# First attention of a decoder: quantised K kept as whole numbers in one bf16 part, two heads on row tiles, parts stored once, LoRA and context work placed inside layer norms

### What does this kernel compute?

```python
def fake_quant(x, scale, zero_point):
    q = jnp.clip(round_ste(x / scale + zero_point), 0, 255)
    return (q - zero_point) * scale
def lora_linear(x, w, b, la, lb):
    return x @ w + b + 2.0 * (x @ la @ lb)
...
qkv = lora_linear(layernorm(x), w_attn, b_attn, la_attn, lb_attn)
q, k, v = split into 16 heads of 16 features
k = fake_quant(k, kv_scale, kv_zero_point); v = fake_quant(v, ...)
scores = where(causal, einsum('bhqd,bhkd->bhqk', q, k) / sqrt(16), -inf)
out = softmax(scores) @ v
x = x + lora_linear(out, w_proj, ...)
x = x + cross_attention(layernorm(x), ctx_768)
... four more sublayers (routed attention, biased attention, state space, experts)
```

### What was edited?

K is rounded and clipped to whole numbers from 0 to 255 and stays so: one bf16 part holds it, the zero point is left out, and the scale goes into the scale of the exponential. A score then needs three products, 48 rows per head, and two heads lie on rows 0 to 49 and 64 to 113 of one slot. `quantized_projections` stores three Q parts and one K part once each, and the loads for a pair repeat K three times by broadcast. A chunk of the maxima is now two heads by at most 512 keys; the causal mask of a chunk is added with four matmuls of 64 rows. LoRA's product runs beside the first layer norm (`LoraWeights`), the context's transposes beside the second (`ContextWork`); x arrives in four pieces that the layer norm waits for one by one, and weights are fetched in `setup`. The core of the diff:

```diff
--- before.py
+++ after.py
-def setup(nc, K, x):
+def setup(nc, K, x, fetch):
...
-                for b in range(B):
-                    sp.dma_start(K.X[:, b * TB:(b + 1) * TB, :],
-                                 x[b].rearrange("(t p) d -> p t d", p=P)).then_inc(loaded, 16)
-
+                for g in range(TT // 4):
+                    sp.dma_start(K.X[:, 4 * g:4 * g + 4, :],
+                                 x[4 * g // TB].rearrange("(t p) d -> p t d", p=P)[:, 4 * g % TB:4 * g % TB + 4, :]).then_inc(K.x_loaded[g], 16)
+                for to, source in fetch[0]:
+                    sp.dma_start(to, source).then_inc(fetch[1], 16)
                 sp.wait_ge(zeroed, 1)
                 sp.dma_start(K.rows.rearrange("(t p) d -> p t d", p=P),
                              K.zeros[:].rearrange("p (a d) -> p a d", a=1).to_broadcast([P, NT * RT // P, D])).then_inc(K.rows_zeroed, 16)
-                sp.wait_ge(loaded, 16 * B)
...
+            if arrived is not None and t % 4 == 0:
+                dve.wait_ge(arrived[t // 4], 16)
...
+            side = None if beside is None else beside(st)
...
+class LoraWeights:
+
+
+    def __init__(self, st, K, Wt, la, lb, loaded):
...
+    def on_tensor(self, pe):
+        pe.wait_ge(*self.loaded)
+        for c in range(DC):
+            last = pe.transpose(self.pw[0:HD, 1, c * P:(c + 1) * P], self.la[:, c, :], self.K.ident[:])
+        last.then_inc(self.turned, 1)
+        pe.wait_ge(self.scaled, 1)
+        for n in range(2 * DC):
+            c, h = divmod(n, 2)
+            if n >= 2:
+                pe.wait_ge(self.copied, n - 1)
+            pe.matmul(self.pw[:, n % 2, 0:self.half], self.laT[:, c, :], self.lb[:, h * self.half:(h + 1) * self.half],
+                      start=True, stop=True).then_inc(self.product, 1)
+
+    def on_scalar(self, act):
+        act.wait_ge(self.turned, 1)
+        act.mul(self.laT[:], self.pw[0:HD, 1, 0:D].rearrange("p (c n) -> p c n", c=DC), 2.0).then_inc(self.scaled, 1)
+        for n in range(2 * DC):
+            act.wait_ge(self.product, n + 1)
+            if n >= 2:
+                act.wait_ge(self.merged, n - 1)
+            act.copy(self.part[:, n % 2, :], self.pw[:, n % 2, 0:self.half]).then_inc(self.copied, 1)
+
+    def on_gpsimd(self, pool):
+        for n in range(2 * DC):
+            c, h = divmod(n, 2)
+            w = self.Wt[:, c, h * self.half:(h + 1) * self.half]
+            pool.wait_ge(self.copied, n + 1)
+            pool.tensor_tensor(w, w, self.part[:, n % 2, :], ALU.add).then_inc(self.merged, 1)
...
+def load_quantized(sp, QP, KP, Qs, Ks, g, slots, ld):
+
+    b, hp = divmod(g, NH // 2)
+    for u in range(2):
+        rows, h = slice(u * WD, u * WD + QROWS), 2 * hp + u
+        sp.dma_start(Ks[rows, g % slots, :],
+                     KP[0, h * HD:(h + 1) * HD, b * S:(b + 1) * S].rearrange("(a r) n -> a r n", a=1).to_broadcast([3, HD, S])).then_inc(ld[g % slots], 16)
+        sp.dma_start(Qs[rows, g % slots, :], QP[:, h * HD:(h + 1) * HD, b * S:(b + 1) * S]).then_inc(ld[g % slots], 16)
...
+def quantized_projections(nc, K, name, Wt, QP, KP, V, bias, quant, loaded, kscale, scale, first):
...
+                store(kint, 1, 0, KP[0], kpart)
+                store(qhi, 1, 0, QP[0], qparts[0])
+                store(qmid, 1, 0, QP[1], qparts[1])
+                store(kint, 2, 1, KP[0], kpart)
+                store(qlo[0], 1, 0, QP[2], qparts[2])
+                sp.wait_ge(stored, 16 * 5)
+                sp.wait_ge(ones_done, 2)
+                for g in range(first[2]):
+                    load_quantized(sp, QP, KP, *first[:2], g, *first[2:])
+                store(qhi, 2, 1, QP[0], qparts[0])
+                store(qmid, 2, 1, QP[1], qparts[1])
+                store(qlo[1], 1, 1, QP[2], qparts[2])
...
+                act.wait_ge(*loaded)
+                take(1, 0)
+                take(0, 0)
+                high(0)
+                take(1, 1)
+                middle(0)
+                take(0, 1)
+                high(1)
+                middle(1)
+
+            @block.gpsimd
+            def _(pool):
+                for u in range(2):
+                    pool.memset(first[1][u * WD + 32:(u + 1) * WD, :, :], 1.0).then_inc(ones_done, 1)
+                    pool.wait_ge(ones_done, u + 1)
+                pool.wait_ge(qhi, 1)
+                pool.tensor_tensor(QF[:, 0, :], QF[:, 0, :], qparts[0][:, 0, :], ALU.subtract).then_inc(qr1[0], 1)
+                pool.wait_ge(qmid, 1)
+                pool.tensor_tensor(qparts[2][:, 0, :], QF[:, 0, :], qparts[1][:, 0, :], ALU.subtract).then_inc(qlo[0], 1)
...
+                def whole(c):
+                    y, link = KF[:, c, :], Link(dve, klink)
+                    link.n = 2 * c
+                    dve.wait_ge(ev, (2 * c + 1) * TN)
+                    link(dve.tensor_scalar(y, y, qs[:, 2:3], qs[:, 1:2], ALU.mult, ALU.add))
+                    link(dve.tensor_scalar(y, y, ROUND, ROUND, ALU.add, ALU.subtract))
+                    dve.tensor_scalar(kpart[:, c, :], y, 0.0, 255.0, ALU.max, ALU.min).then_inc(kint, 1)
...
+                dve.wait_ge(*loaded)
+                dve.reciprocal(qs[:, 2:3], qs[:, 0:1]).then_inc(inv, 1)
+                dve.tensor_scalar(kscale[:], qs[:, 0:1], scale, None, ALU.mult).then_inc(inv, 1)
+                dve.wait_ge(inv, 2)
+                whole(0)
+                whole(1)
+                dve.wait_ge(qhi, 2)
+                dve.tensor_tensor(QF[:, 1, :], QF[:, 1, :], qparts[0][:, 1, :], ALU.subtract).then_inc(qr1[1], 1)
+                take_v(0)
+                take_v(1)
+                dve.wait_ge(qmid, 2)
+                dve.tensor_tensor(qparts[2][:, 1, :], QF[:, 1, :], qparts[1][:, 1, :], ALU.subtract).then_inc(qlo[1], 1)
+                link = Link(dve, vlink)
+                for j in range(0, nv, 2):
+                    if j:
+                        take_v(j)
+                        take_v(j + 1)
+                    dve.wait_ge(evv, j + 2)
+                    quantize(link, V[:, 2 * j:2 * j + 4, :])
...
+def causal_attention(nc, K, name, QP, KP, Qs, Ks, slots, ld, V, Y, kscale):
+
+    HP = NH // 2
+    NG = B * HP
+    KT = S // P
+    KR, KX = QROWS, QROWS + 2
...
+    chunks = [(qt, k0, min(N, (qt + 1) * P - k0)) for qt in range(TB) for k0 in range(0, (qt + 1) * P, N)]
+    closing = [sum(c[0] < (half + 1) * QTN for c in chunks) - 1 for half in range(NQ)]
+    steps = [(qh, a) for qh in range(NQ) for a in range(0, (qh + 1) * QTN, 2)]
...
+    ahead = [4, 6, 8, 10, 12, 14]
+    rows_at, outputs_at = {2: (1, 0), 5: (1, 1)}, {1: (-1, 1), 4: (0, 0)}
+    turned_at = {1: (-1, 1), 3: (0, 0)}
...
+                def maxima(lo, hi):
+                    for c in range(lo, hi):
+                        g, i = divmod(c, nk)
+                        qt, k0, kn = chunks[i]
+                        if i == 0:
+                            pe.wait_ge(ld[g % slots], 64 * (g // slots + 1))
+                        if c >= 2:
+                            pe.wait_ge(mx_read, c - 1)
+                        masked = k0 + kn == (qt + 1) * P
+                        for u in range(2):
+                            r = slice(u * WD, u * WD + KR)
+                            last = pe.matmul(SM[:, c % 2, u, 0:kn], Qs[r, g % slots, qt * P:(qt + 1) * P],
+                                             Ks[r, g % slots, k0:k0 + kn], start=True, stop=True)
+                        if masked:
+                            for x in range(2):
+                                for u in range(2):
+                                    r = slice(u * WD, (u + 1) * WD)
+                                    which, mask = (K.identb[r, :], K.cmask[r, :]) if u == x else (K.cross[r, u, :], K.cross[r, 2 + u, :])
+                                    last = pe.matmul(SM[:, c % 2, u, kn - P:kn], which, mask,
+                                                     start=False, stop=True, skip_group_check=True)
+                        last.then_inc(mx_ready, 1)
...
+                    k = a + j
+                    c0 = visible(qh, k)
+                    r = slice(u * WD, u * WD + KX)
+                    last = pe.matmul(ST[:, u, c0:N], Ks[r, g % slots, k * P:(k + 1) * P],
+                                     Qs[r, g % slots, qh * N + c0:(qh + 1) * N], start=True, stop=True)
+                    last.then_inc(st_ready, 1)
...
+                        act.activation(Pr[:, s % 2, u, j, c0:N], ST[:, u, c0:N], ACT.Exp,
+                                       scale=kscale[:, 0:1]).then_inc(exp_done, 1)
...
+                def maxima(lo, hi):
+                    for c in range(lo, hi):
+                        g, i = divmod(c, nk)
+                        qt, k0, kn = chunks[i]
+                        dve.wait_ge(mx_ready, c + 1)
+                        dve.tensor_reduce(mx[:, g % 2, qt, k0 // N, :], SM[:, c % 2, :, 0:kn], AX.X, ALU.max).then_inc(mx_read, 1)
+                        if i in closing:
+                            half = closing.index(i)
```

(141 more changed lines are left out.)

310 lines of the change are left out of this document (303 added, 7 removed).

### What does the profiler show before the change?

The page is one execution under the profiler, slowest core; times in us unless marked ns, Lnnn a source line. Parts: engine busy times, 40 slices in busy tenths (PEclk is TensorE's granted clock), DMA queues, the critical chain, the costliest instruction groups (busy, mean ns, idle before and its releaser), DMA issues. The chain is left out here.

```text
span 3018.5 us, 37236 instructions
## 1 busy us (share of the span) xinstructions
PE 2120.8 (70%) x13401; PEld 1081.7 (36%) x13405; DVE 1727.6 (57%) x3122; ACT 976.5 (32%) x1721; POOL 893.1 (30%) x1051
## 2 busy tenths in 40 slices
PE   3478888778557996299999981454485595529992
PEld 2224344322432224123333241232142253427992
DVE  2656664566537874277777515897774704436442
ACT  0246665133102331157777710111020020134330
POOL 0222221211022340457555311232263201052224
PEclk8779999878778997689999965555797797559996
DMA  4321110000010000501110032000110000053113
GB/s 133 157 59 37 43 43 7 18 1 0 10 25 1 1 1 16 198 12 32 33 32 25 9 99 66 1 2 3 42 56 28 14 30 4 24 183 126 50 50 94
DMA packets 86525, 133.20 MB, mean 44 GB/s; under 512 B 18309, under 2 KB 58257, under 8 KB 85329
## 3 DMA queue, kind: packets, MB, share of 16 engines
q1 hardware_dynamic: 76673, 118.70, 12.3%
q0 software_dynamic: 3664, 9.32, 1.0%
q10 hardware_dynamic: 6016, 2.89, 0.4%
HBM read 84.94 MB, written 45.68 MB: 43 GB/s over the span
## 5 line engine op out<-in xcount | busy, mean ns | idle before, releaser
L769 DVE TENSOR_REDUCE a_mneg<-a_SM 128x1 f32<-128x1024 f32 (+7 forms) x512 | 489.7, 986 | 232.4 <-PE a_SM L631 122.3
L752 ACT ACTIVATE a_P<-a_ST 128x512 f32<-128x512 f32 (+2 forms) x896 | 474.0, 556 | 243.1 <-PE a_ST L662 234.9
L631 PE MATMUL a_SM<-a_K,a_Q 96*128 96x512 bf16 (+2 forms) x896 | 271.8, 375 | 119.7 <-POOL a_V L583 109.0
L662 PE MATMUL a_ST<-a_Q,a_K 98*128 98x512 bf16 (+2 forms) x896 | 302.7, 368 | 17.3 <-ACT a_P L752 12.7
L680 PE MATMUL a_OP<-a_P,a_V 128*32 128x512 f32 (+3 forms) x1792 | 226.6, 567 | 5.2 <-ACT a_OT L732 3.5
L662 PEld LDWEIGHTS a_ST<-a_Q,a_K 98*128 98x128 bf16 x896 | 82.4, 103 | 242.6 <-ACT a_P L752 214.6
L631 PEld LDWEIGHTS a_SM<-a_K,a_Q 96*128 96x128 bf16 x896 | 85.7, 100 | 199.7 <-POOL a_V L583 109.7
L599 POOL TENSOR_SCALAR_AFFINE_SELECT a_P<-a_P 128x128 f32<-128x128 f32 (+1 forms) x256 | 77.1, 305 | 254.9 <-ACT a_P L752 252.9
L2775 DVE TENSOR_TENSOR experts_hl<-work 128x512 bf16<-128x512 f32 x92 | 83.8, 969 | 88.8 <-POOL work L2625 88.8
L2625 POOL CAST work<-work 128x512 bf16<-128x512 f32 x92 | 73.5, 838 | 198.9 <-PE experts_py L2709 183.7
L161 PE MATMUL n_turned<-ident,work 128*128 128x128 f32 x192 | 34.6, 365 | 133.5 <-DVE work L204 133.5
(11 more groups left out here) (504 smaller groups left out, 4475.2 us busy)
## 6 DMA issues: line engine op xcount, KB each, us to landing
work<-L_ffn_W SPq DMA_DIRECT2D x16, 1024.0 KB, 6.2
a_Q<-q_stacks SPq DMA_DIRECT2D x32, 384.0 KB, 3.8
a_K<-k_stacks SPq DMA_DIRECT2D x32, 384.0 KB, 4.7
conv_tab<-dft_tables SPq DMA_DIRECT2D x8, 1024.0 KB, 4.8
bias_hankel<-bias_rows SPq DMA_DIRECT2D x16, 448.0 KB, 3.4
k_stacks<-a_qkv_k_hi SPq DMA_DIRECT2D x12, 512.0 KB
q_stacks<-a_qkv_q_hi SPq DMA_DIRECT2D x12, 512.0 KB
expert_rows<-zeros SPq DMA_DIRECT2D x1, 5888.0 KB, 24.4
```

The lines of the kernel that those rows point to most:

```text
L631: last = pe.matmul(SM[:, c % 2, k0:k0 + kn], Qs[0:KR, g % slots, u, qt * P:(qt + 1) * P], Ks[0:KR, g % slots, u, k0:k0 + kn], start=True, ...
L662: last = pe.matmul(out[:, c0:N], Ks[0:KX, g % slots, u, k * P:(k + 1) * P], Qs[0:KX, g % slots, u, qh * N + c0:(qh + 1) * N], start=True, ...
L752: act.activation(Pr[:, s % 2, u, j, c0:N], ST[:, (4 * s + x) % 2, c0:N], ACT.Exp, scale=scale).then_inc(exp_done, 1)
L769: dve.tensor_reduce(mneg[:, g % 2, u, qt:qt + 1], SM[:, c % 2, 0:width(qt)], AX.X, ALU.max, negate=True).then_inc(mx_read, 1)
```

### How fast was the old version?

| what | before |
|---|---|
| measured time, median of 3 runs | 3031.12 us (3030.83 to 3033.93) |
| the profiled execution: time, span | 3020.05 us, 3018.5 us |
| busy over the span: PE, DVE, ACT, POOL | 2120.8, 1727.6, 976.5, 893.1 us |
| 300 to 350 us, inside the first attention: PE, DVE, ACT, POOL busy | 45.09, 30.60, 31.24, 14.32 of 50 us |
| granted TensorE clock there | 1.00 |
| 10 to 32 us: PE busy, DMA share | 3.23 us, 0.89 |
| 100 to 157 us: PE, DVE busy, DMA share | 9.29, 28.62 us, 0.49 |

### What did the forecast say?

Transfer waits bound the stretch before the first attention; in it TensorE was fullest, losing time to ScalarE and VectorE waits. 3031 - 85 (front) - 40 (attention) = 2906 us, 8 in 10 between 2870 and 2945; faster 0.97.

### Did it help?

The kernel now needs 3.1% less time.

The changed kernel takes 2937.63 us (median of 4 runs, 2935.14 to 2941.67) against 3030.97 us for the kernel before (3030.08 to 3033.93): ratio 0.9694, 95% interval 0.9682 to 0.9707, 93 us faster. The profiled execution of it took 2941.67 us, span 2940.0 us; that is 78.4 us under the profiled execution of before (3020.05 us), which was quicker than the timed runs of the same kernel. What follows explains the 78 us that the two traces show; where the other 15 us go no trace shows.

A forecast was written before the change was run, and what follows sets the result against it.

The forecast's parts named there:

- the front: Stretch up to the first attention's first reduce: a shorter wait chain brings it from 164 to about 79 us, about 85 us saved.
- the attention: First attention: 16 pairs of heads, 2.5 us saved in each, 40 us in all.
- The first eviction: QKV stage: first K eviction at about 32 us instead of 69 us, small bias loads still queueing behind 5.9 MB of zeros.
- some 46 us: From first eviction to first reduce: K, Q, parts and V keep ScalarE and VectorE busy some 46 us more.
- overlapping the matmuls for the maxima of two heads on row tiles: First attention: overlap removes about 2 us of a pair; the transposed scores give perhaps 0.5 us.
- ScalarE's 13 us per pair: First attention: ScalarE's 13 us per pair, like VectorE's 13 us, stay and hold the period near 17.5 us.
- the 17.5 us forecast: First attention: period of a pair of heads falls from 20 us to near 17.5 us.
- The strongest way to the other side: First reduce at 150 us, TensorE at half clock, 21.5 us per pair: 3041 us; no own chance, same 0.01, slower 0.02.
- the moved context costs nothing in the later layer norm: Later layer norm: context work moved into it adds no time.

### Why the time fell by 93 us where 125 us were forecast

The main cause of the measured outcome is the stretch ahead of the first attention. VectorE's first reduce there (the first maximum over scores) came at 164.27 us before and comes at 91.06 us after, 73.2 us of the 78.5 us by which the two profiled spans differ. Two parts of it are shown. With only the order of the stages undone (context and the LoRA product as stages of their own, weights loaded late) the kernel took 2975.13 us instead of 2937.63 us, and the first reduce came 29.8 us later. With every store of a part (one of the bf16 pieces of Q and K) made three times, as many bytes as before, it took 2947.54 us (on a quicker chip; by the ratio to the kernel before there, 16 us more), and the first reduce came 11.6 us later. If the parts add, 32 us remain, and these are read from the two traces alone. Some 20 us of them lie in the gap between V and the first reduce, 34.9 us before and 3.3 us after: the operands are loaded while V is still being quantised, and GpSimd's longest write of constants no longer stands behind them. Another 8 us lie in the projections with their splits (60.4 us from the first K eviction to V's end before, 52.5 us after), 4 us ahead of them.

The timed difference of 93 us is 15 us more than that of the traces: the profiled execution of before was 10.9 us quicker than the median of its timed runs, that of after 4.0 us slower. Where these 15 us go stays open.

Point by point:

- That the time falls clearly, by a shorter chain ahead of the attention above all, held. The forecast of 2906 us was 32 us too low, within its range of 2870 to 2945 us. In part that was luck: by the traces the front gave 73 us instead of 85 us and the attention 6 us instead of 40 us, and a fall of only 78 us from 3031 us would have ended at 2953 us, outside the range.
- The first eviction, the first copy of a K projection from where TensorE left it, was forecast at 32 us, because small loads queue behind the 5.9 MB of zeros, and came at 35.29 us. The reason held: SyncE needed 17.12 us to issue the load of a bias, to 22.96 us, and issued the last load of the layer norm's stage at 30.02 us, to 31.00 us. That came last in the stage, behind ScalarE's last copy at 29.12 us, and the projections started at 31.44 us; from their first matmul to the first eviction it took 3.85 us more, about what the forecast is off by. The layer norm itself was held up too, but did not end last: its square root stands behind LoRA's copies on ScalarE and came at 20.41 us, though its statistics were done by 12.6 us.
- From there to the first reduce some 46 us were put down, from the work of ScalarE and VectorE; it took 55.8 us. TensorE set the first half of it: its f32 projections of Q and K ran from 31.44 to 62.04 us (30.60 us; V's 13.98 us followed). Then VectorE worked almost without a gap from 64.73 us until V was quantised at 87.74 us. The mis-sized term is the stage's length, by 10 us; the front gave 73 us instead of 85 us.
- The attention was to give 40 us, 2.5 us in each of 16 pairs of heads, by overlapping the matmuls for the maxima of two heads on row tiles, that is on different rows of the array. The overlap is there, but a pair went only from 20.21 to 18.70 us. The step that failed is that ScalarE's 13 us per pair would stay. The scale of the exponential became a column of a tile, and each exponential of 128x512 went from 597 to 684 ns; 24 exponentials make 2.1 us per pair. With the scale as a constant a pair took 17.80 us, close to the 17.5 us forecast. The Trainium skill's page "ScalarE: Activation LUTs", section "What ACT_TABLE_LOAD costs", states that each pointer operand of one column adds about 93 ns to an activation; the 87 ns measured agree.
- Even those 1.5 us per pair were mostly given back. From the first pair's result to the fifteenth's they saved 15.9 us (267.3 us after, 283.2 us before), some 5 us less than 14 times 1.5 us, since the first two of these pairs still ran at a clock between half and full. The last stretch, from the fifteenth pair's result to the last, took 31.0 us instead of 22.8 us, granted 0.50 to 0.62 from 400 us on where before it was granted 1.00. From the first reduce to the second layer norm the attention took 365.8 us, before 371.7 us: 6 us of the 40 us.
- The strongest way to the other side was to be a first reduce at 150 us together with a TensorE that, emptier, is granted half its clock in the attention, 21.5 us per pair. The late first reduce did not come, but half clock was near. The prediction tied it to an emptier TensorE; the runs showed otherwise. With the 48-row scores of the change but both heads on the same rows, TensorE was busy 50.00 of 50 us at clock 0.50, a pair took 34.1 us, and the kernel took 3163.57 us. With the same order of work and 96 rows, made by repeating the same parts, it was granted 1.00 and took 2945.22 us, which the intervals do not separate from the changed kernel's 2937.63 us. So at full clock the row tiles' overlap is worth 0.5 us per pair (18.70 us against 19.19 us), and yet with 48 rows per head the change could not do without them.
- That the moved context costs nothing in the later layer norm held: from that layer norm on, the two traces differ by 0.6 us.

### What carries over to other kernels?

Before counting on a faster matmul stage, look at what every instruction of the other engines will look like afterwards, operands included: a constant turned into a column of a tile made each exponential 87 ns slower and took 0.9 us of the 2.4 us that a pair of heads would have gained. Summing over 48 rows in place of 96 left a 512-column score matmul at 381 ns, and with one head's 48 rows at a time TensorE stayed at half clock here: fill the freed rows with another head, or keep 96 rows. Here the latter, by repeating rows, came out the same to within the intervals. In a chain of stages with barriers, first look for loads and side work that can sit inside another stage: here the order of the stages alone was worth 30 of the 78 us that the traces show.

### What did the runs show of the hardware that had not been expected?

- The busier TensorE had the lower clock in three runs that differ in how the rows of the scores are filled: granted 0.50 (1.2 GHz) with score matmuls of 48 and 50 rows, both heads on the same rows, at 50.00 us busy of 50; 1.00 (2.4 GHz) with 96 and 98 rows at 47.03 of 50 us, and with two heads of 48 and 50 rows on two row tiles at 44.41 of 50 us.
- An exponential with its scale from a column of a tile took 684 ns for 128x512, with a constant 596 ns.
- At half clock, with TensorE busy 50.00 of 50 us, the slower exponential cost nothing: 3163.57 us with the scale from the tile, 3163.72 us with the constant.
- The first load that SyncE issued behind the 5.9 MB of zeros took long to issue: 10.94 us before, 17.12 us after, 16.95 us with the old order of stages, ending at 21.2, 23.0 and 21.4 us of the span.
